# A chain of blocked adjacency products: the second half of the projection runs among the steps of the first product, A sums are kept in DRAM, and sums of U blocks run on VectorE

## The diff under test

- The units come in another order (ORDER). Only the first 16 are projected ahead of the first step; each of the first 8 steps carries two more units on all engines (iteration), which the diff puts between the matmuls of the step.
- In hop 0, GpSimd still makes each sum of two A panels, and ScalarE's queue stores it to DRAM (a_sums). Hops 1 and 2 load the stored sum: one load per step and no sum.
- Sums of U blocks move from GpSimd to VectorE.
- RAW goes from 5 to 4 buffers, x gets three buffers of its own, the PSUM banks are shared out anew, and the loads of Y are spread over steps.

```diff
+ORDER = [*range(NB), *range(NB + QB, 2 * NB), *range(NB, NB + QB)]
...
-RAW = 5
+RAW = 4
+XIN = 3
...
+def loads(t):
+
+    return len(terms(t)[0]) if t < NP * QB else 1
+
+
 def raw_before(t):
-    return sum(len(terms(i)[0]) for i in range(t))
+    return sum(loads(i) for i in range(t))
 
 
 def l_sums_before(t):
-    return sum(len(terms(i)[0]) == 2 for i in range(t))
+    return sum(loads(i) == 2 for i in range(t))
+
+
+def kept_before(t, slot):
+
+    return sum(loads(i) == 2 and raw_before(i) % RAW == slot for i in range(t))
+
+
+PAIRED = [r for r, p in enumerate(PRODUCTS) if len(p[0]) == 2]
...
+    if n == 0:
+        return {2: [8], 7: [9, 10, 11, 12, 13]}.get(s, [])
...
+        a_sums = nc.dram_tensor("a_sums", [len(PAIRED) * QB, P, LK], F32, kind="Internal").ap()
...
+        x_norm = x_res
...
+        ps_turn = pb("ps_turn", [P, W])
+        ps_proj = [pb(f"ps_proj{i}", [P, TERMS * C]) for i in range(3)]
+        ps_hop = [pb(f"ps_hop{i}", [P, W]) for i in range(4)]
...
             def load_a(t):
                 used = terms(t)[0]
-                for i, (q, c) in enumerate(used):
+                s = t % QB
+                for i in range(loads(t)):
                     k = raw_before(t) + i
                     if k >= RAW:
-                        user = next(s for s in range(t + 1) if raw_before(s + 1) > k - RAW)
+                        user = next(j for j in range(t + 1) if raw_before(j + 1) > k - RAW)
                         sp.wait_ge(a_ready, user + 1)
-                    s = t % QB
-                    sp.dma_start(a_raw[:, k % RAW, :], adj[(2 * q + c) * QB + s, :, :]
-                                 ).then_inc(a_landed[k % RAW], 16)
-
-            def load_y(hop, q):
-
-                for half in range(2):
-                    if hop == 0:
-                        for v in range(2):
-                            sp.wait_ge(y_stored[v], 16 * QB * (q[1] + 1))
-                    if hop == 0 and q != (0, 1) and half == 1:
-                        sp.wait_ge(turned, UNITS)
-                    if hop == 0 and q == (1, 1):
-                        for v in range(2):
-                            sp.wait_ge(u_moved[v], 16 * NB)
-                    if q == (0, 1):
-                        sp.wait_ge(r_ready, QB * (NP * hop + LAST_READ[1, 0] + 1))
-                    elif hop:
-                        old = {(1, 0): (1, 1), (0, 0): (0, 0), (1, 1): (0, 1)}[q]
-                        sp.wait_ge(r_ready, QB * (NP * (hop - 1) + LAST_READ[old] + 1))
-                    rows = slice(4 * half, 4 * half + 4)
-                    sp.dma_start(u_blocks[:, HOME[hop + 1][q], rows, :].rearrange("p b w -> p (b w)"),
-                                 spill[HOPS - 1 - hop, q[1], q[0], :, 4 * half * W:4 * (half + 1) * W]
-                                 ).then_inc(y_landed[q][half], 16)
+                        if loads(user) == 2 and raw_before(user) == k - RAW:
+                            sp.wait_ge(sum_kept[k % RAW], 16 * kept_before(user + 1, k % RAW))
+                    if loads(t) == len(used):
+                        q, c = used[i]
+                        tile = adj[(2 * q + c) * QB + s, :, :]
+                    else:
+                        if t == NP * QB:
+                            for slot in range(RAW):
+                                sp.wait_ge(sum_kept[slot], 16 * kept_before(t, slot))
+                        tile = a_sums[PAIRED.index(t // QB % NP) * QB + s, :, :]
+                    sp.dma_start(a_raw[:, k % RAW, :], tile).then_inc(a_landed[k % RAW], 16)
...
+            for i in range(3, NB + 5):
+                load_x(i)
+            load_y(0, (1, 0), 0)
+            load_y(0, (0, 0), 0)
 
             for t in range(STEPS):
                 n, s = divmod(t, QB)
                 hop, r = divmod(n, NP)
+                for i in (NB + 5 + 2 * t, NB + 6 + 2 * t):
+                    if i < UNITS:
+                        load_x(i)
                 if t + 3 < STEPS:
                     load_a(t + 3)
-                if s == 1:
-                    if r == LAST_READ[1, 0]:
-                        load_y(hop, (0, 1))
-                    if hop + 1 < HOPS and r == LAST_READ[1, 1]:
-                        load_y(hop + 1, (1, 0))
-                    if hop + 1 < HOPS and r == NP - 1:
-                        load_y(hop + 1, (0, 0))
-                        load_y(hop + 1, (1, 1))
+                if t == 1:
+                    load_y(0, (1, 0), 1)
+                    load_y(0, (0, 0), 1)
+                if t in (7, 8):
+                    load_y(0, (1, 1), t - 7)
+                if r == LAST_READ[1, 0] and s in (1, 4):
+                    load_y(hop, (0, 1), s // 4)
+                if hop + 1 < HOPS and r == LAST_READ[1, 1] and s in (1, 4):
+                    load_y(hop + 1, (1, 0), s // 4)
+                if hop + 1 < HOPS and r == NP - 1 and s in (1, 3):
+                    load_y(hop + 1, (0, 0), s // 3)
+                if hop + 1 < HOPS and r == NP - 1 and s in (5, 7):
+                    load_y(hop + 1, (1, 1), s // 7)
...
             def sum_left(t):
-                used, sign = terms(t)[:2]
-                if len(used) == 1:
+                if loads(t) == 1:
                     return
+                sign = terms(t)[1]
                 for i in range(2):
                     pool.wait_ge(a_landed[raw_slot(t, i)], raw_landings(t, i))
                 first, second = (a_raw[:, raw_slot(t, i), :] for i in range(2))
                 nc.gpsimd.tensor_tensor(first, first, second, ALU.add if sign > 0 else ALU.subtract
                                         ).then_inc(a_summed, 1)
-
-            def sum_right(k):
-                if not summed_pair(k):
-                    return
-                n, blk = divmod(k, QB)
-                used, sign = PRODUCTS[n % NP][2:4]
-                j = r_sums_before(k)
-                if j >= 2:
-                    older = next(i for i in range(k) if r_sums_before(i + 1) == j - 1)
-                    pool.wait_ge(r_ready, older + 1)
-                wait_u(pool, k)
-                nc.gpsimd.tensor_tensor(r_sum[:, j % 2, :], home(n // NP, used[0], blk), home(n // NP, used[1], blk),
-                                        ALU.add if sign > 0 else ALU.subtract).then_inc(r_summed, 1)
...
+            for i in range(NB):
+                store_unit(i)
             for t in range(STEPS):
                 if t + 2 < STEPS:
                     sum_left(t + 2)
-                if t + 1 < STEPS:
-                    for k in prepared_at(t + 1):
-                        sum_right(k)
+                for i in (NB + 2 * t, NB + 2 * t + 1):
+                    if i < UNITS:
+                        store_unit(i)
                 for k in x_added_at(t):
                     add_x(k)
...
+            def iteration(i):
+                if i < UNITS:
+                    if i + 1 < UNITS:
+                        turn(i + 1)
+                    project(i)
...
+                iteration(NB + 2 * t)
                 pe.wait_ge(a_ready, t + 1)
                 for j in range(4):
+                    if j == 2:
+                        iteration(NB + 2 * t + 1)
...
+            def keep_sum(t):
+                if loads(t) == 2:
+                    tile = PAIRED.index(t // QB) * QB + t % QB
+                    act.dma_start(a_sums[tile, :, :], a_raw[:, raw_slot(t, 0), :]
+                                  ).then_inc(sum_kept[raw_slot(t, 0)], 16)
...
                     left_hi(t + 1)
+                    keep_sum(t + 1)
+                iteration(NB + 2 * t)
+                iteration(NB + 2 * t + 1)
+                if t == 0:
+                    right_hi(6)
+                    right_hi(7)
...
+                nc.vector.tensor_tensor(r_sum[:, j % 2, :], home(n // NP, used[0], blk), home(n // NP, used[1], blk),
+                                        ALU.add if sign > 0 else ALU.subtract).then_inc(r_summed, 1)
...
+                ahead = [6, 7] if t == 0 else prepared_at(t)
+                for k in ahead[:2]:
+                    sum_right(k)
                 if t >= 2:
                     gather(t - 2)
+                iteration(NB + 2 * t)
                 if t + 1 < STEPS:
                     left_lo(t + 1)
-                for k in prepared_at(t):
+                iteration(NB + 2 * t + 1)
+                for k in ahead:
                     right_lo(k)
```

More of the change, by code:

```diff
@@ L84, in prepared_at @@
         out = [QB * (n + 1) + 4, QB * (n + 1) + 5]
-    elif s == 0 and n:
+    elif s == 0:
         out = [QB * n + 6, QB * n + 7]
@@ L131, in build @@
         ident = sb("ident", [P, P])
+        x_in = sb("x_in", [P, XIN, W])
         bn = sb("bn", [P, HB, 6])
-        mean_var = sb("mean_var", [P, HB, 2])
-        std = sb("std", [P, HB])
-        rstd = sb("rstd", [P, HB])
+        mean_var = sb("mean_var", [P, 2, HB, 2])
+        std = sb("std", [P, 2, HB])
+        rstd = sb("rstd", [P, 2, HB])
         eps = sb("eps", [P, 1])
```

(236 more changed lines are left out.)

6 lines of the change are left out of this document (1 added, 5 removed).

## The computation

```python
def chebyshev(adj, x, order):          # adj @ x, adj^2 @ x, adj^3 @ x
    def step(carry, _):
        nxt = jnp.einsum('ij,bjc->bic', adj, carry)
        return (nxt, nxt)
    _, xs = lax.scan(step, x, None, length=order)
    return jnp.moveaxis(xs, 0, -1)

h = jnp.maximum(layernorm(x, axis=-1), 0.0)
parts = [h[..., None], chebyshev(adj, h, 3), chebyshev(adj, h, 3)]
x_all = jnp.concatenate(parts, axis=3)
out = x + jnp.einsum('bnik,iok->bno', x_all, weight)
```

## Baseline

| | us |
|---|---|
| median of 3 runs (1112.84 to 1120.6) | 1116.91 |
| the profiled execution, time | 1117.15 |
| its span | 1115.3 |
| PE busy | 1042.4 (93%) |
| DVE busy | 779.4 (70%) |
| POOL busy | 607.7 (54%) |
| ACT busy | 364.4 (33%) |

### Its profile

One profiled execution on the slowest core, in us unless ns is written; L12 is line 12 of the kernel. 1 busy time (PEld: TensorE's weight loads), 2 busy tenths in 40 slices (PEclk: granted clock), 3 DMA queues, 4 the chain that ended last, 5 costly groups with the idle time before them and its releaser, 6 DMA issues.

```text
span 1115.3 us, 12602 instructions
## 1 busy us (share of the span) xinstructions
PE 1042.4 (93%) x4544; PEld 848.7 (76%) x4544; DVE 779.4 (70%) x1074; ACT 364.4 (33%) x531; POOL 607.7 (54%) x343
## 2 busy tenths in 40 slices
PE   5887759999999999799999999998999999999998
PEld 4665538888878888688888778886788887788887
DVE  6778824688957866457897677664877788587663
ACT  5665642322323322233232232331323232233221
POOL 1334410378945634512787548475955786776342
PEclk9999979999999999899999999999899999999999
DMA  6897786454565455633555655558454665866463
GB/s 236 311 321 267 261 336 227 151 189 175 203 263 190 151 190 195 256 113 113 189 191 192 255 191 191 190 187 317 179 202 173 233 217 187 298 222 222 146 216 124
DMA packets 68174, 236.17 MB, mean 212 GB/s; under 512 B 7568, under 2 KB 7568, under 8 KB 65040
## 3 DMA queue, kind: packets, MB, share of 16 engines
q1 hardware_dynamic: 54288, 193.42, 48.5%
q0 software_dynamic: 9216, 33.56, 7.9%
q10 hardware_dynamic: 4608, 8.39, 2.0%
HBM read 193.40 MB, written 33.55 MB: 203 GB/s over the span
## 4 chain that ended last, share of the span: by engine, by line
PE 55%; DMA 13%; DVE 12%; POOL 7%; issue 6%; ACT 5%; SPq 1%; POOLq 0%; ACTq 0%; DVEq 0%
PE ps_hop L410 9%; DMA a_raw<-panels 9%; PE ps_hop L411 9%; PE ps_hop L412 9%; PE ps_turn L410 9%; PE ps_turn L412 9%; PE ps_turn L411 9%; DVE a_lo L547 6%; DMA y_spill<-u_blocks 4%; POOL r_sum L344 3%; POOL a_raw L331 3%; ACT u_blocks L447 3%; ACT a_hi L458 2%; DVE r_ring L552 2%; DVE u_blocks L569 2%
## 5 line engine op out<-in xcount | busy, mean ns | idle before, releaser
L331 POOL TENSOR_TENSOR a_raw<-a_raw 128x1024 f32<-128x1024 f32 x120 | 322.3, 2687 | 274.8 <-DMA a_raw<-panels 274.6
L547 DVE TENSOR_TENSOR a_lo<-a_raw,a_hi 128x1024 fp32r<-128x1024 f32 x168 | 284.0, 1691 | 195.2 <-ACT a_hi L458 194.9
L458 ACT ACTIVATE a_hi<-a_raw 128x1024 fp32r<-128x1024 f32 x168 | 178.3, 1062 | 640.2 <-PE ps_turn L412 223.3
L410 PE MATMUL ps_hop<-r_ring,a_hi 128*128 128x512 f32 x672 | 265.2, 395 | 26.1 <-DVE a_lo L547 26.1
L410 PE MATMUL ps_turn<-r_ring,a_hi 128*128 128x512 f32 x672 | 262.4, 390 | 4.7 <-DVE a_lo L547 4.6
L411 PE MATMUL ps_hop<-r_ring,a_hi 128*128 128x512 f32 x672 | 264.4, 393 | 0.0
L412 PE MATMUL ps_hop<-r_ring,a_lo 128*128 128x512 f32 x672 | 264.0, 393 | 0.0
L411 PE MATMUL ps_turn<-r_ring,a_hi 128*128 128x512 f32 x672 | 261.5, 389 | 0.0
L412 PE MATMUL ps_turn<-r_ring,a_lo 128*128 128x512 f32 x672 | 261.5, 389 | 0.0
L344 POOL TENSOR_TENSOR r_sum<-u_blocks 128x512 f32<-128x512 f32 x120 | 196.7, 1649 | 89.3 <-DVE r_ring L552 89.2
L552 DVE TENSOR_TENSOR r_ring<-r_sum,r_ring 128x512 fp32r<-128x512 f32 x120 | 174.2, 1464 | 1.9 <-ACT r_ring L471 1.9
(11 more groups left out here) (31 smaller groups left out, 571.5 us busy)
## 6 DMA issues: line engine op xcount, KB each, us to landing
a_raw<-panels SPq DMA_DIRECT2D x288, 512.0 KB, 4.1
y_spill<-u_blocks POOLq DMA_DIRECT2D x32, 768.0 KB, 4.9
u_blocks<-y_spill SPq DMA_DIRECT2D x24, 1024.0 KB, 7.5
u_blocks<-x_units SPq DMA_DIRECT2D x32, 256.0 KB, 3.1
u_blocks<-u_blocks POOLq DMA_DIRECT2D x32, 256.0 KB, 3.2
x_res<-x_units SPq DMA_DIRECT2D x32, 256.0 KB, 3.9
out<-u_blocks ACTq DMA_DIRECT2D x32, 256.0 KB, 2.4
u_blocks<-weight SPq DMA_DIRECT2D x1, 448.0 KB, 3.5
```

The source lines that it names most:

```text
L331: nc.gpsimd.tensor_tensor(first, first, second, ALU.add if sign > 0 else ALU.subtract).then_inc(a_summed, 1)
L410: nc.tensor.matmul(bank[:], hi, u_lo, start=jb == 0, stop=False)
L458: nc.scalar.activation(a_hi[:, t % 2, :], a_raw[:, raw_slot(t, 0), :], ACT.Copy).then_inc(a_hi_ready, 1)
L547: nc.vector.tensor_tensor(a_lo[:, t % 2, :], a_raw[:, raw_slot(t, 0), :], a_hi[:, t % 2, :].bitcast(F32), ALU.subtract).then_inc(a_ready, 1)
```

## On the chip

Run time went up by 0.57%.

The changed kernel took 1124.89 us (median of 20 runs, 1119.3 to 1128.75), the kernel before 1118.62 us beside it: a ratio of 1.0057, 95% interval 1.0043 to 1.0071. The change makes the kernel 0.6% slower. The profiled execution's span grew from 1115.3 to 1122.9 us.

A forecast was written before the change was run, and what follows sets the result against it. The prediction took TensorE to bound the products, with operands coming late. From 1117 us it subtracted 25 (projection) and 22 (hops 1 and 2) and added 22 (hop 0), giving 1092; it predicted 1090 us, range 1068 to 1115.

The forecast's parts named there:

- a gain in the projection: Projection and first product: eight mixed steps take 105 us, product one ends near 183 us instead of 209, gaining about 25.
- a gain in hops 1 and 2: Hops 1 and 2: without A sums on GpSimd or late U sums, 112 steps go from 5.65 to 5.45 us, gaining about 22.
- a loss in hop 0: Hop 0's 40 paired steps: store, load, sum and high part take about 12 us against 10.9 for two steps, costing about 22.
- a way to the slower side: Hop 0 and mixed steps: crowded DMA makes the loop 14 us and mixed steps 14 us each, giving about 1125 us.

## Afterwards

### Why the prediction was wrong

The prediction was 1090 us, 1068 to 1115, and faster; the time was 1124.89 us, against 1118.62 before, and so slower by 0.6%. It summed three terms, a gain in the projection, a gain in hops 1 and 2 and a loss in hop 0, and the loss was mis-sized: 22 us in the sum, 49.6 in the trace.

A step is 24 matmuls on one panel of A, and hop 0 is the first 56 of 168. The main cause of the outcome is the wait for the stored sum in hop 0: a buffer of A is loaded again only when the sum in it has landed in DRAM. With the same stores sent from a resting buffer, so that no load waits for one, steps 10 to 42 fell from 7.03 to 5.98 us each and the time to 1086.47 us, 0.979 of the kernel before. With the kept sums undone altogether, four buffers and all else as changed, the stretch from step 10 to step 58 (the rest of hop 0) took 271.1 us in place of 322.2 and the kernel 0.9878 of the time before. Of these 51.1 us, 41.3 went with the wait; about 10 stayed with the traffic of the stores, or with what that run changed beside the wait. So the kept sums lose 51.1 us there and win 17.3 in hops 1 and 2: without them the rest of the change made the kernel 1.2% faster.

- **The mixed projection: right.** It was to gain 25 us, since TensorE fills the gaps of the second half of the projection with the first product. The traces show 22.3 us: step 10 is reached at 193.70 us in place of 215.95. The parts came out too: the first 16 units ended at 82.3 us, where 78 were expected, and the eight mixed steps took about 106, where 105 were. No run undoes the mixing alone.
- **Hops 1 and 2: right in size, half right in reason.** They were to gain 22 us, as GpSimd sums no A panels any more and no longer makes U sums late. They gained 19.8 us, and TensorE has no idle time in a window of 120 us there (532 matmuls, 5.4 us per step of 24). With the U sums put back on GpSimd these hops took the same 607 us; with the kept sums undone, 624.3 us, where they took 626.8 before the change. The 5.65 us per step that the prediction started from stands in no row that it read (they give 5.7), but it came out: from step 58 to 160 a step took 5.63 us before and 5.44 after. So the kept sums make this gain, and the place of the U sums does not.
- **Hop 0: the right loop, the wrong length.** This is the step that failed. The prediction named the loop: with four buffers a slot is loaded again only when the sum in it is stored, so store, load, sum and high part repeat every two steps. It put the store at 4.1 us, as long as a load, the load at its old 4.1, the sum at 2.8 and the high part at 1.06, about 12 us, and a loss of 22 us over 40 steps. The chain of waits shows 5.95 us for the store, 5.51 for the load and 2.41 for the sum, with the issues between 14.5 us; the high part is not in it, as the store starts beside it. Against 10.9 us for two steps that is 1.8 us per step.
- **Not all of hop 0 ran at that loop.** Over 40 steps 1.8 us would make 72, and the stretch lost 49.6. Steps 10 to 34 ran at the loop (7.34 us each) and lost 42.5 us; steps 34 to 42 lost 5.2; steps 42 to 58, which took 5.96 us each already before the change, lost 1.9. The prediction had charged every paired step alike. Why the loop did not hold after step 34 no run shows.
- **Why the transfers were longer.** In steady state a store from one pair of slots runs beside the two loads for the other pair. Stores that met no load, at 337.0 and 357.5 us, landed in 2.6 us; the one at 232.4 us, beside loads issued at 231.1 and 231.5, took 5.9. The later load of a pair took 4.4 us in the kernel before and 5.6 in the changed one (medians, 205 to 320 us). The Trainium skill, DMA: Bandwidth & Descriptors, section "Issuing engines are not separate DMA queues", says that transfers issued by different engines run on the same 16 DMA engines and interleave; the trace agrees, as stores from ScalarE's queue and loads from SyncE's lengthen each other. The old load time was taken from a stretch with no stores in it, and over both loads of a pair, where the sum waits for the later one.

The prediction also named a way to the slower side, a loop of 14 us with mixed steps of 14 us each, and put it at 1125 us. That figure is close to the measured time by luck. By the prediction's own rule such a loop costs (14 − 10.9) / 2 × 40 = 62 us, and the mixed steps 7 us of their gain, which gives 1139; and the mixed steps did not lengthen, while the loop held in only a part of hop 0. With 50 in place of 22 us in hop 0, the sum itself gives 1117 − 25 − 22 + 50 = 1120 us. The range allowed a loss in hop 0 of at most 45 us, about 13.1 us for the loop in 40 steps; a loop that adds two kinds of traffic to the one whose time it is made of needed more room.

### What to carry to other kernels

When a buffer gets a second reader, here a store, that reader's landing time joins the loop in which the buffer is refilled: add up store, load and work, and divide by the steps that the buffers span. Take the durations of the transfers under the traffic that the change makes: the later load of a pair took 5.6 us beside a store, where the old trace had 4.4, and a store 5.9, where it took 2.6 alone. A queue's total of waits does not tell whether a wait costs: with an eighth of each sum stored SyncE still waited 168.5 us for stores from 190 to 480 us, and the rest of hop 0 lost 12.3 us against no stores at all, where the changed kernel with 210.4 us of the same wait lost 51.1. Work saved later (17.3 us in two hops) must be set against the loop that pays for it (51.1 us in one, against the same kernel without kept sums).

### What the runs showed of the hardware that was not expected

VectorE's low part of a summed U block, 128x512 from two operands in SBUF, took 1464 ns on average before the change, 1469 with the kept sums undone (GpSimd sums A in all hops) and 729 in the changed kernel, where GpSimd sums A only in hop 0. The group of that operation in the kernel without kept sums (busy us, mean ns, idle before):

```profile
L612 DVE TENSOR_TENSOR r_ring<-r_sum,r_ring 128x512 fp32r<-128x512 f32 x120 | 174.0, 1469 | 6.2 <-ACT r_ring L511 6.2
```

And in the changed kernel:

```profile
L615 DVE TENSOR_TENSOR r_ring<-r_sum,r_ring 128x512 fp32r<-128x512 f32 x120 | 85.1, 729 | 6.2 <-ACT r_ring L513 6.2
```

These means hide two kinds of instruction. In the kernel without kept sums, from 560 to 620 us (start us, duration us):

```profile
570.15 0.68 DVE L612 TENSOR_TENSOR r_ring<-r_sum,r_ring 128x512 fp32r<-128x512 f32 x1
581.51 3.02 POOL L364 TENSOR_TENSOR a_raw<-a_raw 128x1024 f32<-128x1024 f32 x1 [2.11 <-DMA a_raw<-panels]
582.20 2.87 DVE L612 TENSOR_TENSOR r_ring<-r_sum,r_ring 128x512 fp32r<-128x512 f32 x1
```

The first low part, at 570.15, meets no sum of GpSimd and takes 0.68 us. The second starts within a sum and takes 2.87, until 0.5 us after the sum's end. The Trainium skill, GPSIMD Engine Reference, section "Key points", says that GpSimd shares its SBUF interfaces with VectorE and contends with VectorE instructions that have two SBUF inputs; these rows agree.

The landing time of a store depended on what it met as much as on its bytes. One of 512 KB took 2.6 us alone and 5.9 beside loads; one of 64 KB took 1.6 us alone (at 302.0 us, with an eighth of each sum stored) and a median of 2.7 over 19 stores, most of them beside loads.
